# Graph-layer kernel: edge blocks placed one ahead, chunk groups from the ninth row tile of y, half the source one-hots on ScalarE

## The edit

Three edits. `places(1)` and `prefix(1)` run ahead of the loop and each later block one step of two units sooner. `START` goes from 96 to 72, so the 104 groups are dealt over 80 slots (from n = 9) and not over 56 (from n = 12). VectorE makes the source one-hots of chunks 2 and 3 alone; for chunks 0 and 1 ScalarE computes relu(1 - (iota - s)^2), where s, the source's place in its tile counted from 1, moves from field 6 of the record to field 7, with 0 in field 6, so that fields 6 and 7 (bf16) read together as one f32 are s, the bias of the square; GpSimd applies all the weights, in two instructions of two chunks each.

```diff
-START = 96
+START = 72
...
-            def weighted(k):
-                act.wait_ge(ohd_ok, k + 1)
+            def apart_of(k):
                 for c in range(CG // 2):
-                    act.activation(mvt[:, k % 2, c, 0:TT + 1], ohd[:, k % 2, c, 0:TT + 1], ACT.Copy,
-                                   scale=rl_b[:, k * CG + c, 0:2].bitcast(F32)).then_inc(mva_ok, 1)
+                    act.activation(apart[:, k % 2, c, :], iota[:, :], ACT.Square, scale=-1.0,
+                                   bias=rl_b[:, k * CG + c, 6:8].bitcast(F32)).then_inc(apart_ok, 1)
+
+            def source_hot(k):
+                act.wait_ge(apart_ok, (k + 1) * CG // 2)
+                if k >= 2:
+                    act.wait_ge(ch_mm, k - 1)
+                act.activation(ohs[:, k % 2, 0:CG // 2, :], apart[:, k % 2, :, :], ACT.Relu, scale=-1.0,
+                               bias=ones[:, 0:1]).then_inc(ohsa_ok, 1)
...
                         if k == 0:
-                            weighted(0)
+                            act.wait_ge(adj_sum, 2)
+                            act.wait_ge(rl_in, 16)
+                            apart_of(0)
+                            source_hot(0)
                         if k + 1 < NGR:
-                            weighted(k + 1)
+                            apart_of(k + 1)
                         if 1 <= k < NGR - 1:
                             cleared(k - 1)
+                        if k + 1 < NGR:
+                            source_hot(k + 1)
...
                 pool.wait_ge(ohd_ok, k + 1)
-                nc.gpsimd.tensor_tensor(mvt[:, k % 2, 2:CG, 0:TT + 1], ohd[:, k % 2, 2:CG, 0:TT + 1], ..., ALU.mult).then_inc(mvp_ok, 1)
+                for c in range(0, CG, 2):
+                    nc.gpsimd.tensor_tensor(mvt[:, k % 2, c:c + 2, 0:TT + 1], ohd[:, k % 2, c:c + 2, 0:TT + 1], ..., ALU.mult).then_inc(mvp_ok, 1)
...
-                v.scalar_tensor_tensor(out=rec_b[:, :, 6 - a], ...)
+                v.scalar_tensor_tensor(out=rec_b[:, :, 7 - 2 * a], ...)
...
+            places(1)
...
-                if u % 2 and (u + 1) // 2 < NBLK:
-                    places((u + 1) // 2)
+                if u % 2 and (u + 3) // 2 < NBLK:
+                    places((u + 3) // 2)
...
+            every, rest = slice(0, CG), slice(CG // 2, CG)
-                one_hot(k, 5, ohd, ohd_ok)
-                one_hot(k, 6, ohs, ohs_ok)
+                one_hot(k, 5, ohd, every, ohd_ok)
+                one_hot(k, 7, ohs, rest, ohs_ok)
...
-            prefix(0)
+            for b in range(2):
+                prefix(b)
-                if u % 2 == 0 and s == 4 and u // 2 + 1 < NBLK:
-                    prefix(u // 2 + 1)
+                if u % 2 == 0 and s == 4 and u // 2 + 2 < NBLK:
+                    prefix(u // 2 + 2)
...
-                pe.wait_ge(ohs_ok, k + 1)
                 for c in range(CG):
-                    if c < CG // 2:
-                        pe.wait_ge(mva_ok, k * CG // 2 + c + 1)
-                    else:
-                        pe.wait_ge(mvp_ok, k + 1)
+                    if c == 0:
+                        pe.wait_ge(ohsa_ok, k + 1)
+                    if c == CG // 2:
+                        pe.wait_ge(ohs_ok, k + 1)
+                    if c % 2 == 0:
+                        pe.wait_ge(mvp_ok, k * CG // 2 + c // 2 + 1)
```

More of the change, by code:

```diff
@@ L210, in build @@
         mvt = at(CST + 12704, [128, 2, CG, 128], F32, "mvt")
+        apart = at(CST + 17344, [128, 2, CG // 2, TT], F32, "apart")
         blank_w = at(CST + 16800, [128, 2 * BW], BF16, "blank_w")
@@ L325, in build @@
         rec_w = sem("rec_w")
-        mva_ok = sem("mva_ok")
+        apart_ok = sem("apart_ok")
+        ohsa_ok = sem("ohsa_ok")
         mvp_ok = sem("mvp_ok")
@@ L762, in _ @@
                 pool.wait_ge(ohd_ok, k + 1)
-                nc.gpsimd.tensor_tensor(mvt[:, k % 2, 2:CG, 0:TT + 1], ohd[:, k % 2, 2:CG, 0:TT + 1],
-                                        rl_b[:, k * CG + 2:(k + 1) * CG, 0:2].bitcast(F32).broadcast_to([128, CG - 2, TT + 1]),
-                                        ALU.mult).then_inc(mvp_ok, 1)
+                for c in range(0, CG, 2):
+                    nc.gpsimd.tensor_tensor(mvt[:, k % 2, c:c + 2, 0:TT + 1], ohd[:, k % 2, c:c + 2, 0:TT + 1],
+                                            rl_b[:, k * CG + c:k * CG + c + 2, 0:2].bitcast(F32).broadcast_to([128, 2, TT + 1]),
+                                            ALU.mult).then_inc(mvp_ok, 1)
             with pool.Fori(0, NT // 2) as it:
@@ L872, in _ @@
                 floor_div(tc[:, a, :], ec[:, a, :], TT)
-                v.scalar_tensor_tensor(out=rec_b[:, :, 6 - a], in0=tc[:, a, :], scalar=-float(TT), in1=ec[:, a, :],
+                v.scalar_tensor_tensor(out=rec_b[:, :, 7 - 2 * a], in0=tc[:, a, :], scalar=-float(TT), in1=ec[:, a, :],
                                        op0=ALU.mult, op1=ALU.add)
@@ L879, in _ @@
             dve.wait_ge(ohb_ok, 1)
-            v.tensor_scalar(rec_b[:, :, 5:7], rec_b[:, :, 5:7], 1.0, None, ALU.add)
+            v.tensor_scalar(rec_b[:, :, 5::2], rec_b[:, :, 5::2], 1.0, None, ALU.add)
             def one_hot(b):
@@ L929, in scaled @@
                 return v.tensor_scalar(dst, src, mv[:, 0:1], rstd[:, 0:1], ALU.subtract, ALU.mult)
-            v.memset(rec_b[:, :, 7:8], 0.0)
+            v.memset(rec_b[:, :, 6:7], 0.0)
             v.tensor_copy(rec_b[:, :, 0:2].bitcast(F32), wc[:, :, None])
@@ L1058, in _, with one_hot @@
             dve.wait_ge(rl_in, 16)
-            def one_hot(k, a, oh, done):
-                v.tensor_tensor(oh[:, k % 2, :, 0:TT], iota[:, None, :].broadcast_to([128, CG, TT]),
-                                rl_b[:, k * CG:(k + 1) * CG, a:a + 1].broadcast_to([128, CG, TT]),
+            def one_hot(k, a, oh, chunks, done):
+                m = chunks.stop - chunks.start
+                v.tensor_tensor(oh[:, k % 2, chunks, 0:TT], iota[:, None, :].broadcast_to([128, m, TT]),
+                                rl_b[:, k * CG + chunks.start:k * CG + chunks.stop, a:a + 1].broadcast_to([128, m, TT]),
                                 ALU.is_equal).then_inc(done, 1)
+            every, rest = slice(0, CG), slice(CG // 2, CG)
             def y_low(i, h):
@@ L1086, in _ @@
                         if k + 2 < NGR:
-                            one_hot(k + 2, 5, ohd, ohd_ok)
+                            one_hot(k + 2, 5, ohd, every, ohd_ok)
                         blocks = adj[:, bass.ds(first[k % RB], CG * BW)].rearrange("p (b c) -> p b c", b=2)
@@ L1091, in _ @@
                         if k + 2 < NGR:
-                            one_hot(k + 2, 6, ohs, ohs_ok)
+                            one_hot(k + 2, 7, ohs, rest, ohs_ok)
                     if n == NT - 1:
```

## The computation

```python
# x: 1250 x 1024; src, dst: 40000 edges among 1250 nodes, sorted by dst
xn = layernorm(x)
# graph layer
w_out, w_in = segment_sum(edge_w, src), segment_sum(edge_w, dst)
c = edge_w * rsqrt(w_out[src] * w_in[dst])
deg_out, deg_in = max(count(src), 1), max(count(dst), 1)
msg = (xn * rsqrt(deg_out)[:, None])[src] * c[:, None]
agg = segment_sum(msg, dst) * rsqrt(deg_in)[:, None]
x1 = x + relu(agg @ W + b) + linear_attention(xn, W_qkv, b_qkv)
# 8 experts, the best 2 of each token, up to 391 tokens each
out = x1 + moe(layernorm(x1))
```

## Baseline

| what | value |
|---|---|
| device time, median of 3 | 1588.85 us |
| profiled execution's own time; its span | 1586.87 us; 1585.2 us |
| TensorE busy, share of the span | 1399.3 us, 88% |
| VectorE, ScalarE, GpSimd busy | 936.0, 478.4, 620.3 us |
| mean granted TensorE clock | 0.95 |
| `rec_d` scatters (L749), 320 | 407.5 us busy, 1273 ns each, 42.8 to 557.8 us |
| source products (L1497), 8 to a group | from 588.2 to 816.6 us |
| one `ohd` or `ohs` of four chunks on VectorE (L1062) | 681 ns (`ohd`) |
| one weighting of two chunks on GpSimd (L763) | 616 ns |
| one weighting of one chunk on ScalarE (L581) | 393 ns |
| TensorE busy, 820 to 860 us (behind the groups) | 39.14 us of 40 |
| VectorE busy, 700 to 720 us | 18.57 us of 20 |

### Its profile

One profiled execution on the slowest core, in us unless ns is written; L12 is line 12 of the kernel. 1 busy time (PEld: TensorE's weight loads), 2 busy tenths in 40 slices (PEclk: granted clock), 3 DMA queues, 4 the chain that ended last, 5 costly groups with the idle time before them and its releaser, 6 DMA issues.

```text
span 1585.2 us, 23040 instructions
## 1 busy us (share of the span) xinstructions
PE 1399.3 (88%) x7624; PEld 1162.8 (73%) x7624; DVE 936.0 (59%) x1945; ACT 478.4 (30%) x980; POOL 620.3 (39%) x558
## 2 busy tenths in 40 slices
PE   1889988899988968888889999657999999999996
PEld 1668777678777746666677777437798898897894
DVE  7776556674666039888976454794535526526431
ACT  2451112120112125555652221302334324324320
POOL 1678788888888732222211111002123122122110
PEclk9999999999999979999999999557999999999998
DMA  8202211320212430000014433308457457566531
GB/s 229 55 3 56 59 19 32 85 56 3 56 23 38 124 81 15 2 1 1 2 29 116 130 128 103 133 11 218 133 149 228 142 164 221 146 177 208 143 100 35
DMA packets 68595, 144.69 MB, mean 91 GB/s; under 512 B 19196, under 2 KB 29604, under 8 KB 68517
## 3 DMA queue, kind: packets, MB, share of 16 engines
q1 hardware_dynamic: 43628, 103.51, 21.3%
q0 software_dynamic: 22896, 38.65, 11.6%
q10 hardware_dynamic: 1993, 1.51, 0.4%
HBM read 113.63 MB, written 32.26 MB: 92 GB/s over the span
## 4 chain that ended last, share of the span: by engine, by line
PE 51%; POOL 21%; issue 13%; DVE 11%; ACT 3%; DMA 2%; POOLq 0%; DVEq 0%; SPq 0%
POOL rec_d L749 20%; PE P L1334 13%; PE P L1335 13%; PE P L1336 13%; PE P L1497 5%; DVE ohd L1062 2%; PE P L1489 2%; PE P L1606 2%; PE P L1552 1%; DVE hits L1236 1%; ACT mvt L581 1%; DVE adj L1090 1%; DMA yraw<-y_d 1%; PE P L1545 1%; DVE ohs L1062 1%
## 5 line engine op out<-in xcount | busy, mean ns | idle before, releaser
L749 POOL DMA_INDIRECT rec_d<-rec_b,place_e x320 | 407.5, 1273 | 143.5 <-issue 132.8
L1334 PE MATMUL P<-s_hi,xt_hi 128*125 128x512 f32 x480 | 203.2, 423 | 35.7 <-DVE s_lo L913 28.4
L1336 PE MATMUL P<-s_hi,xt_lo 128*125 128x512 f32 x480 | 192.2, 400 | 0.0
L1335 PE MATMUL P<-s_lo,xt_hi 128*125 128x512 f32 x480 | 192.0, 400 | 0.0
L1334 PE MATMUL P<-ex_hi,s_hi 128*128 128x392 f32 x512 | 177.0, 346 | 5.1 <-PE P L1336 5.1
L1335 PE MATMUL P<-ex_lo,s_hi 128*128 128x392 f32 x512 | 175.6, 343 | 0.0
L1336 PE MATMUL P<-ex_hi,s_lo 128*128 128x392 f32 x512 | 174.9, 342 | 0.0
L811 POOL DMA_INDIRECT out<-arow,places_tok x32 | 41.4, 1293 | 334.4 <-DVE arow L1308 325.5
L1297 DVE TENSOR_TENSOR gf<-sg,P 128x392 f32<-128x392 f32 x32 | 18.0, 563 | 201.4 <-ACT sg L690 201.4
L763 POOL TENSOR_TENSOR mvt<-ohd,rl_b 128x252 f32<-128x252 bf16 x104 | 64.0, 616 | 183.9 <-DVE ohd L1062 183.9
L1334 PEld LDWEIGHTS P<-s_hi,xt_hi 128*125 128x125 f32 x480 | 91.2, 190 | 57.9 <-DVE xt_lo L866 17.6
(11 more groups left out here) (264 smaller groups left out, 2792.5 us busy)
## 6 DMA issues: line engine op xcount, KB each, us to landing
raw<-wmain SPq DMA_DIRECT2D x32, 512.0 KB, 5.0
raw<-wpre SPq DMA_DIRECT2D x32, 512.0 KB, 5.5
raw<-wgate SPq DMA_DIRECT2D x32, 512.0 KB, 4.2
raw<-wpost SPq DMA_DIRECT2D x32, 512.0 KB, 4.8
rec_d<-rec_b,place_e POOLq DMA_INDIRECT x320, 2.6
attn_d<-sa SPq DMA_DIRECT2D x8, 625.0 KB
xin<-x SPq DMA_DIRECT2D x10, 448.0 KB
xt<-x SPq DMA_DIRECT2D x10, 448.0 KB
```

Of the source, the lines that this page charges most:

```text
L749: pool.indirect_dma_start(out=rec_d, out_offset=bass.IndirectOffsetOnAxis(ap=place_e[:, k:k + 1], axis=0), in_=rec_b[:, k, :].bitcast(F32) ...
L1334: mm(out, lh, rh, start=first, stop=False)
L1335: mm(out, lh, rl_, start=False, stop=False)
L1336: return mm(out, ll, rh, start=False, stop=last)
```

## Measured

The kernel now needs 1.6% less time.

The changed kernel takes 1565.57 us (1559.74 to 1566.92, 4 runs) where the kernel before takes 1589.31 us beside it: ratio 0.9843, 95% interval 0.9816 to 0.9869. That is some 24 us faster, and outside the range of 1537 to 1561 us that the prediction gave. The profiled execution took 1566.71 us, its span 1565.0 us (before: 1586.87 and 1585.2). The direction was right, the gain a little over half of the 42 us forecast.

A forecast was written before the change was run, and what follows sets the result against it. The prediction took the records, then the groups, to bound the kernel: starting near 557 us and ending near 773 instead of 816.6 saves 43 us, less a little for a late reload, 42 us, giving 1547 us, range 1537 to 1561.

The forecast's parts named there:

- The records end some 10 us sooner; the first one-hot near 556.5 us.: GpSimd's scatters: placing blocks one ahead removes its waits, some 10 us, so VectorE's first one-hot comes near 556.5 us.
- VectorE's extra early placement: Ahead of TensorE's first tiles: may hold them by some us, spare time as long as the records end last.
- The stage of the groups begins near 557 us, inside row tile 9, whose splits hide among the groups.: Groups and slots: start near 557 us inside row tile 9 and end near 773 instead of 816.6.
- TensorE then has most: 80 x 0.70 + 104 x 1.45 = 207 us, with waits 216.: Stage of the groups: TensorE's slots take 56 us and groups 151, in sum 207, some 216 with left-over waits.
- the ring: Pair of groups in flight: one-hot 0.68, addition 0.70, clearing 0.60, products with small matmuls 1.7, some 3.8 us with hand-overs.
- GpSimd rises to 1.2 us a group and is harmless.: Stage of the groups: GpSimd's work rises to 1.2 us a group, below TensorE, which then has most.
- The change takes 0.3 us of VectorE's 1.85 a group.: Stage of the groups: VectorE's three passes cost about 1.85 us a group, of which the change takes 0.3.
- The gain of the stage reaches the end nearly whole.: Behind the groups: TensorE is busy throughout, so 43 us, less a little for a late reload, give 42 us.
- The other side, ScalarE's order making the kernel slower.: Groups: ScalarE's fixed order overlaps pairs badly, 2.6 us a group, stage 270 us, kernel 1600 us; chance of slower 0.03.

## Afterwards

### Why the prediction was right in direction and wrong in size

The prediction gave 1547 us; the kernel takes 1565.57. The main cause of the gain is that the row tiles and the groups start behind the records sooner and together: placing the blocks one ahead made the kernel 13 us faster alone (1577.5 beside 1590.4 us), starting the groups at row tile 9 another 22 (1555.8). The 22 us come from 24 slots of row tiles 9 to 11 that now run between the groups, in time that was passing there anyway: 104 groups with 56 slots took 231 us from the first small matmul to the last, with 80 slots 230. The new split of the work then gave back 7 to 10 us (1565.6).

- **The records end some 10 us sooner; the first one-hot near 556.5 us.** Right, a little too small. GpSimd's waits for the blocks are gone, the first one-hot starts at 555.02 us where it started at 566.58. VectorE's extra early placement, which I thought might hold TensorE's first tiles, cost nothing: with the placement one ahead alone TensorE reached the end of row tile 9 near 553 us, where it had been near 558.
- **The stage of the groups begins near 557 us, inside row tile 9, whose splits hide among the groups.** Right: TensorE's first group matmul is at 555.84 us. It waited 10.6 us for it in row tile 9.
- **TensorE then has most: 80 x 0.70 + 104 x 1.45 = 207 us, with waits 216.** This is the step that failed. The stage took 243 us (556 to 799), and both terms were too small: TensorE was busy 216 us and not 207 (some of it by the lower clock, as told below), and its left-over waits were 27 us and not 9. Of the waits, 15.8 us stand ahead of every fourth group, where TensorE's own queue loads 16 offsets into registers in 1.10 us (26 such loads); the forecast had no term for that, nor for the register operation of 46 ns ahead of each matmul with a moving address. With the offsets loaded once, and with that all but 16 of the 416 register operations ahead of the small matmuls gone, the kernel took 1544.5 us, 21 less, and the stage 220 us. But TensorE was idle for 27 us in it as before, now for ScalarE's clearing above all: behind the loads stood the ring, the round of one-hot, weighting, products, addition and clearing that each pair of groups goes through. What fell was its busy time, from 216 to 193 us: 15 us in the small matmuls (42.0 to 26.8), the rest in matmuls that were the same, under a granted clock of 0.98 in place of 0.93. So these 220 us are 193 busy and 27 idle, where the forecast's 216 were 207 and 9: they come near it by other terms. The kernel before has the same loads; they don't explain what the change gained, only why its stage was not as short as forecast.
- **GpSimd rises to 1.2 us a group and is harmless.** Wrong. GpSimd is busy 1.35 us a group in one stretch, and in the changed kernel 52 of the 104 destination one-hots of VectorE start under it. These take 847 ns on average, the other 52 take 677. That one-hot is the first hop of the ring. With GpSimd's second weighting left out, all else as changed, the one-hot averaged 684 ns and the kernel took 1552.8 us, 12.7 us less. GpSimd as an engine that TensorE waits for is ruled out: such waits are 0.3 us in all.
- **The change takes 0.3 us of VectorE's 1.85 a group.** Near enough as a busy time (the halved source one-hot takes 0.43 us in place of 0.67 to 0.70), and worth next to nothing: with the old split the kernel took 1555.8 us, with the new one less GpSimd's second weighting 1552.8. VectorE's wait for TensorE's products ahead of the next one-hot grew from 22.5 to 45.2 us between these two: the source one-hot that was halved does not stand in the ring, it filled time in which VectorE would wait.
- **The gain of the stage reaches the end nearly whole.** Right: the stage ends 18 us sooner (near 799.7 us, where 773 was forecast), and the span is 20.2 us shorter.
- **The other side, ScalarE's order making the kernel slower.** It did not come about. The ring over ScalarE is real, since clearing one eighth of the columns of each group's banks made the changed kernel 10 us faster (1555.4 us).

On how GpSimd stretches VectorE, the Trainium skill bears, page "SBUF — State Buffer", section "Who interferes with whom": a VectorE instruction with two inputs in SBUF contends with a GpSimd instruction that reads SBUF; the port pair that they share is an exclusive lock, and the order of issue decides which of them is blocked. This trace agrees: the one-hot (both inputs in SBUF) that starts at 703.56 us under a GpSimd pair that ends at 703.80 ends 0.54 us after it, the one at 701.29 under a pair that ends at 701.83 ends 0.54 us after that, and one not overlapped takes 0.68; the addition, which has an input in PSUM, stays within 0.69 to 0.70 us beside GpSimd at work (687 to 704 ns over all 104).

Two things stay open. The first is how much of the split's cost came by the longer one-hot. In the profiled executions the stage took 243 us in the changed kernel (556 to 799) and 231 in the kernel without the split (557 to 788). Of these 12 us TensorE's waits have 3.2 and its busy time, for the same matmuls, has 8.8; the granted clock was 0.93 in the one and 0.96 in the other, and the same 832 products took 127.4 us and 122.5. Whether the split lowers the clock by its waits, or this is the one execution that was traced of each, no run shows. With groups from row tile 12 as before, where both traces have 0.96, the split still cost 8 us, of the stage's 7 us 5.3 in waits; so not all of it is the clock. A longer one-hot costs only where it is waited for: in the kernels with the short clearing and with the offsets loaded once it averaged 865 and 913 ns, and both were faster than the changed kernel. The second is how the savings add up: 21, 12.7 and 10 us were each measured alone on the changed kernel and need not add up.

### What to carry to other kernels

When a stage is to be sized by TensorE's work, read the queue's own rows too: loads of registers and address arithmetic between matmuls have no busy time of their own, and a kernel without most of them was 21 us faster here. And ask whether TensorE sets the stage at all: 24 more slots made it no longer, and with one cause of its waits gone the next one took up the same 27 us. Work moved from a busy engine to a free one gains only if it stood in the ring that sets the pace; here VectorE's halved source one-hot did not, while the work pushed on to GpSimd to make room on ScalarE reached into the VectorE pass that did. So before work is moved, look at what the receiving engine's longer stretch will lie beside.

### What the runs showed of the hardware that was not expected

- Loading 16 registers on TensorE's queue took 1.10 us (1101 to 1411 ns), and TensorE stood still ahead of the fourth group in 23 cases of 25; in the changed kernel's trace 15.8 of the 22.7 us of TensorE's waits ahead of groups behind the first stand ahead of groups 4, 8, 12 and so on (added up from the timeline).
- Four small matmuls took 0.58 us with their register operations between them (at 706.68 us) and 0.25 at 704.07 us, right behind a slot and with no wait of TensorE ahead of them. With the offsets loaded once nearly all took 0.25. The profile shows both as busy.
- VectorE's destination one-hot of 0.68 us took up to 1.09 us when it started under GpSimd's two-input operation, and in 48 of 52 such cases ended 0.54 to 0.55 us after GpSimd's pair. It goes the other way too: GpSimd's second weighting of a group, which starts while VectorE's half source one-hot runs, took 0.79 us on average, the first 0.61. A VectorE addition that read PSUM was not touched.
- With TensorE's queue freed, the same one-hot averaged 913 ns and not 762, as 70 of the 104 then start under GpSimd's stretch, and the kernel was still 21 us faster: the length of an instruction tells nothing until it is known what waits for it.
